# Queries, keys and values from two overlapping ranges of 128 channels instead of two ranges of 96

### What does this kernel compute?

```python
wq_in = fake_quant(w_in)                         # (3*192, 192)
qkv = jnp.einsum('bsd,ed->bse', x, wq_in)        # x = layernorm(h), 3072 tokens x 192
q, k, v = jnp.split(qkv, 3, axis=-1)
...
y = jnp.einsum('bsd,ed->bse', ctx, wq_out)
r = fake_quant(y) + fake_quant(x)
mean = r.mean(axis=(0, 1))
var = r.var(axis=(0, 1))
rn = (r - mean) / jnp.sqrt(var + BN_EPS)
return fake_quant(rn)
```

### What was edited?

XT and the weights `win` take all 128 partitions: the first block holds channels 0 to 127, the second channels 64 to 191, so channels 64 to 127 lie in both. A chain of two matmuls over 96 rows becomes one over 128 rows and one over the 64 rows that are left, in partitions 64 to 127 of the second block or 0 to 63 of the first, by turns. All four wide matmuls of a group's queries and keys come first, then the turning of the next group, then the four narrow ones; ScalarE copies the next group's turned tokens ahead of all queries. The values get the same split. The channel norm takes the same overlapping ranges for its output, its residual and its statistics.

```diff
-        win = sb("win", [HC, 2, 3 * C])
+        win = sb("win", [P, 2, 3 * C])
-        XT = sb("XT", [HC, 2, B * T], F32, lower)
+        XT = sb("XT", [P, 2, B * T], F32, lower)
...
-                load(win[:, :, :], a["w_in"], "win_in")
+                for dst, src in ((win[0:HC, 0, :], a["w_in"][:, 0, :]), (win[HC:P, 0, :], a["w_in"][0:P - HC, 1, :]),
+                                 (win[0:P - HC, 1, :], a["w_in"][64:HC, 0, :]), (win[P - HC:P, 1, :], a["w_in"][:, 1, :])):
+                    load(dst, src, "win_in")
...
-                            mm = pe.transpose(slot(last_slot(g))[0:HC, c, j * P:(j + 1) * P],
-                                              hg[:, g % 2, j, c * HC:(c + 1) * HC], ident[:, :])
+                            mm = pe.transpose(slot(last_slot(g))[:, c, j * P:(j + 1) * P],
+                                              hg[:, g % 2, j, c * 64:c * 64 + P], ident[:, :])
...
-                def queries_keys(g, k):
+                def remaining(odd):
+                    return slice(0, 64) if odd else slice(64, P)
+
+                def query_key_slot(m):
+                    return slot(QK_SLOTS[m // 2])[0:HC, m % 2, 0:GT]
+
+                def queries_keys_wide(g):
 
                     pe.wait_ge(s["xg"], g * 4 + 4)
-                    if g == 0 and k == 0:
+                    if g == 0:
                         pe.wait_ge(s["h1"], END)
-                    if g >= 2:
-                        pe.wait_ge(s["qk_in"], g * 4 - 2 + 2 * k)
-                    for h in range(2):
-                        m = 2 * k + h
-                        for c in range(2):
-                            mm = pe.matmul(slot(QK_SLOTS[k])[0:HC, h, 0:GT], win[:, c, m * HC:(m + 1) * HC],
-                                           XT[:, c, g * GT:(g + 1) * GT],
-                                           start=c == 0, stop=c == 1)
-                        mm.then_inc(s["qk"], 1)
+                    for m in range(4):
+                        if g >= 2 and m % 2 == 0:
+                            pe.wait_ge(s["qk_in"], g * 4 - 2 + m)
+                        pe.matmul(query_key_slot(m), win[:, m % 2, m * HC:(m + 1) * HC],
+                                  XT[:, m % 2, g * GT:(g + 1) * GT], start=True, stop=False, skip_group_check=True)
+
+                def queries_keys_narrow(g):
+                    for m in range(4):
+                        r = remaining(m % 2)
+                        pe.matmul(query_key_slot(m), win[r, 1 - m % 2, m * HC:(m + 1) * HC],
+                                  XT[r, 1 - m % 2, g * GT:(g + 1) * GT], start=False, stop=True, skip_group_check=True
+                                  ).then_inc(s["qk"], 1)
...
-                    for q in range(4):
-                        for c in range(2):
-                            mm = pe.matmul(slot(V4_SLOT)[0:HC, q // 2, (q % 2) * 256:(q % 2) * 256 + C],
-                                           XT[:, c, g * GT + 2 * q * T:g * GT + 2 * (q + 1) * T],
-                                           win[:, c, 2 * C:3 * C], start=c == 0, stop=c == 1)
+
+                    def out(q):
+                        return slot(V4_SLOT)[0:HC, q // 2, (q % 2) * 256:(q % 2) * 256 + C]
+
+                    def tokens(q):
+                        return slice(g * GT + 2 * q * T, g * GT + 2 * (q + 1) * T)
+
+                    turns = ((0, 0), (2, 1), (1, 0), (3, 1))
+                    for q, odd in turns:
+                        pe.matmul(out(q), XT[:, odd, tokens(q)], win[:, odd, 2 * C:3 * C], start=q % 2 == 0, stop=False,
+                                  skip_group_check=True)
+                    for q, odd in turns:
+                        r = remaining(odd)
+                        mm = pe.matmul(out(q), XT[r, 1 - odd, tokens(q)], win[r, 1 - odd, 2 * C:3 * C], start=False,
+                                       stop=True, skip_group_check=True)
                     mm.then_inc(s["v4"], 1)
...
                 for g in range(1, NG):
-                    queries_keys(g, 0)
+                    queries_keys_wide(g)
                     if g + 1 < NG:
                         last_turn(g + 1)
-                    queries_keys(g, 1)
+                    queries_keys_narrow(g)
                     last_values(g)
...
                 for g in range(1, NG):
-                    queries_keys_in(g, 0)
                     if g + 1 < NG:
                         last_turned(g + 1)
+                    queries_keys_in(g, 0)
                     queries_keys_in(g, 1)
                     last_values_in(g)
...
-                            mm = pe.matmul(banks(g)[:, o, :], wout[:, c, o * HC:(o + 1) * HC], part(cT, g)[:, c, :],
+                            mm = pe.matmul(banks(g)[:, o, :], wout[:, c, o * 64:o * 64 + P], part(cT, g)[:, c, :],
                                            start=c == 0, stop=c == 1)
...
-                        for c in range(2):
-                            mm = pe.transpose(pt[:, j * C + c * HC:j * C + (c + 1) * HC],
-                                              RN[:, c, g * GT + j * P:g * GT + (j + 1) * P], identb[0:HC, 0:HC])
+                        tok = slice(g * GT + j * P, g * GT + (j + 1) * P)
+                        pe.transpose(pt[:, j * C:j * C + P], RN[:, 0, tok], identb[:, :])
+                        mm = pe.transpose(pt[:, j * C + P:(j + 1) * C], RN[64:P, 1, tok], identb[64:P, 64:P])
```

More of the change, by code:

```diff
@@ L670, in _ @@
                 last_turn(0)
-                queries_keys(0, 0)
-                queries_keys(0, 1)
+                queries_keys_wide(0)
+                queries_keys_narrow(0)
                 mix_turn(END)
@@ L794, in last_turned @@
                             act.activation(XT[:, c, g * GT:(g + 1) * GT].rearrange("p (b t) -> p b t", t=T)[:, :, t0:t1],
-                                           slot(last_slot(g))[0:HC, c, j0:j1].rearrange("p (b t) -> p b t", t=t1 - t0),
+                                           slot(last_slot(g))[:, c, j0:j1].rearrange("p (b t) -> p b t", t=t1 - t0),
                                            ACT.Copy).then_inc(s["xg"], 1)
@@ L1079, in project_largest @@
                                            apply_absolute_value=True))
-                    v.wait_ge(s["win_in"], 16)
-                    v.tensor_reduce(wmax[0:HC, 0:1], win[:, :, :].rearrange("p c n -> p (c n)"), AX.X, ALU.max,
+                    v.wait_ge(s["win_in"], 64)
+                    v.tensor_reduce(wmax[:, 0:1], win[:, :, :].rearrange("p c n -> p (c n)"), AX.X, ALU.max,
                                     apply_absolute_value=True).then_inc(s["wmaxes"], 1)
@@ L1089, in project_weights @@
                     st.did(v.tensor_copy(SC[:, S_WIN:S_WIN + 1], wmax[:, 2:3]))
-                    one(v.tensor_scalar(win[:, :, :], win[:, :, :], wmax[0:HC, 3:4], MAGIC, ALU.mult, ALU.add))
+                    one(v.tensor_scalar(win[:, :, :], win[:, :, :], wmax[:, 3:4], MAGIC, ALU.mult, ALU.add))
                     st.did(v.tensor_scalar(win[:, :, :], win[:, :, :], -MAGIC, None, ALU.add))
@@ L1422, in _ @@
                         x = XT[:, :, n // 2 * GT:(n // 2 + 1) * GT]
-                        act.activation(x, x, ACT.Identity, scale=SC[0:HC, F_X:F_X + 1], bias=SC[0:HC, F_M:F_M + 1])
+                        act.activation(x, x, ACT.Identity, scale=SC[:, F_X:F_X + 1], bias=SC[:, F_M:F_M + 1])
             @block.vector
@@ L1588, in channel_norm @@
             "rn", "rn_magic", "rn_int", "turned", "added")}
-        Y = LA[0:HC, 0:2 * B * T].rearrange("p (c n) -> p c n", c=2)
-        RN = LA[0:HC, 2 * B * T:3 * B * T].bitcast(BF16).rearrange("p (c n) -> p c n", c=2)
+        Y = LA[:, 0:2 * B * T].rearrange("p (c n) -> p c n", c=2)
+        RN = LA[:, 2 * B * T:3 * B * T].bitcast(BF16).rearrange("p (c n) -> p c n", c=2)
         diag = sb("diag4", [P, P])
@@ L1593, in channel_norm @@
         m = sb("m4", [P, 4])
-        stat = sb("stat4", [HC, 2, NG, 6])
-        mv = sb("mv4", [HC, 2, 2])
-        vr = sb("vr4", [HC, 2])
+        stat = sb("stat4", [P, 2, NG, 6])
+        mv = sb("mv4", [P, 2, 2])
+        vr = sb("vr4", [P, 2])
         def part(x, g):
@@ L1601, in banks @@
         def banks(g):
-            return PS[0:HC, 2 * (g % 3):2 * (g % 3) + 2, 0:GT]
+            return PS[:, 2 * (g % 3):2 * (g % 3) + 2, 0:GT]
         with nc.Block() as block:
@@ L1607, in _ @@
                 gp.wait_ge(s["var"], 1)
-                gp.tensor_tensor(out=vr[:, :], in0=vr[:, :], in1=neghalf[0:HC, 0:2], op=ALU.pow).then_inc(s["rstd"], 1)
+                gp.tensor_tensor(out=vr[:, :], in0=vr[:, :], in1=neghalf[:, 0:2], op=ALU.pow).then_inc(s["rstd"], 1)
             @block.tensor
@@ L1648, in magic @@
                 def magic(x, scale, g, done):
-                    act.activation(part(x, g), part(x, g), ACT.Identity, scale=scale, bias=SC[0:HC, F_M:F_M + 1]
+                    act.activation(part(x, g), part(x, g), ACT.Identity, scale=scale, bias=SC[:, F_M:F_M + 1]
```

(16 more changed lines are left out.)

### Where does the old version spend its time?

The page is one execution under the profiler, slowest core; times in us unless marked ns, Lnnn a source line. Parts: engine busy times, 40 slices in busy tenths (PEclk is TensorE's granted clock), DMA queues, the critical chain, the costliest instruction groups (busy, mean ns, idle before and its releaser), DMA issues. The chain is left out here.

```text
span 964.8 us, 14474 instructions
## 1 busy us (share of the span) xinstructions
PE 735.3 (76%) x5189; PEld 572.9 (59%) x5190; DVE 659.0 (68%) x1182; ACT 459.2 (48%) x767; POOL 270.4 (28%) x224
## 2 busy tenths in 40 slices
PE   4949999999999999999646208620491699999990
PEld 3426677767768577776435107410391599999980
DVE  6899989998988993245585999788819522222225
ACT  3424555556565634344597948772530122222223
POOL 2313324150513230000001830000200366666650
PEclk8558999999999999999855555555555699999995
DMA  7200000000000000000000000000380011111117
GB/s 215 53 25 1 25 1 25 1 25 1 25 1 1 1 1 1 0 1 1 1 1 2 1 0 2 1 1 0 85 283 0 25 60 61 60 62 61 54 39 294
DMA packets 17428, 36.13 MB, mean 37 GB/s; under 512 B 4831, under 2 KB 11751, under 8 KB 17248
## 3 DMA queue, kind: packets, MB, share of 16 engines
q1 hardware_dynamic: 12096, 25.31, 8.4%
q0 software_dynamic: 5280, 10.14, 3.5%
HBM read 25.99 MB, written 10.13 MB: 37 GB/s over the span
## 5 line engine op out<-in xcount | busy, mean ns | idle before, releaser
L2221 ACT ACTIVATE xT<-PS 128x256 f32<-128x256 f32 x55 | 21.1, 383 | 155.9 <-PE PS L2167 155.9
L2194 PE MATMUL PS<-W,hT 128*128 x440 | 80.6, 327 | 0.0
L2270 DVE COPY yb<-PS 128x192 f32<-128x192 f32 x55 | 19.7, 357 | 88.6 <-PE PS L2194 88.6
L2150 POOL DMA_INDIRECT y_rows<-yb,rows_to x55 | 64.4, 1171 | 51.2 <-DVE yb L2270 36.1
L399 POOL TENSOR_TENSOR rs<-vp,neghalf 128x3 f32<-128x3 f32 x16 | 19.5, 1216 | 205.0 <-DVE vp L883 198.1
L2194 PEld LDWEIGHTS PS<-W,hT 128*128 128x128 f32 x440 | 70.2, 190 | 0.1
L572 PE MATMUL PS<-hT,wkf 96*128 96x384 f32 x192 | 65.9, 501 | 1.3 <-ACT hT L764 1.3
L1234 POOL TENSOR_TENSOR LA<-LA,rm 112x1152 f32<-112x1152 f32 x16 | 33.8, 2119 | 115.0 <-DVE rm L1461 115.0
L2144 POOL DMA_INDIRECT xb<-x_rows,rows_from x55 | 53.9, 981 | 40.8 <-POOLq L1821 24.4
L541 PE MATMUL PS<-xf,w 96*128 96x384 f32 x192 | 63.9, 489 | 0.0
L2180 PE MATMUL PS<-xT,Wb 128*128 128x128 f32 x440 | 59.9, 280 | 0.0
(11 more groups left out here) (353 smaller groups left out, 1806.3 us busy)
## 6 DMA issues: line engine op xcount, KB each, us to landing
yk<-y_rows SPq DMA_DIRECT2D x8, 576.0 KB, 7.4
W<-in_w SPq DMA_DIRECT2D x1, 3072.0 KB, 20.4
LA<-in_patches SPq DMA_DIRECT2D x7, 384.0 KB, 3.2
x_rows<-X SPq DMA_DIRECT2D x4, 576.0 KB, 18.8
out_dram<-H SPq DMA_DIRECT2D x4, 576.0 KB, 4.0
hc<-in_text SPq DMA_DIRECT2D x8, 192.0 KB, 2.4
W<-in_w SPq DMA_DIRECT2D x2, 768.0 KB, 9.4
W<-in_w SPq DMA_DIRECT2D x2, 512.0 KB, 13.7
```

Source lines behind the costliest of these rows:

```text
L2150: gp.indirect_dma_start(Y_rows, bass.IndirectOffsetOnAxis(blocks["to"][:, b:b + 1], 0), yb[:, b % 2, :], None, bounds_check=2 * B * T - 1, ...
L2194: mm = pe.matmul(PS[:, 6 + par, 0:C], hT[:, par, m * P:(m + 1) * P], W2[:, bass.ds(e * 4 + m, 1), :].rearrange("p a n -> p (a n)"), start= ...
```

### What were the times without the change?

| | |
|---|---|
| median of 3 runs | 966.12 us (963.08 to 966.35) |
| the profiled execution's own time | 966.58 us, span 964.8 us |
| mean granted TensorE clock | 0.808 of full speed |
| TensorE busy over the span | 735.3 us (76%) |
| VectorE / ScalarE busy | 659.0 us (68%) / 459.2 us (48%) |
| L621 (queries and keys), 128 matmul records from 360.5 to 469.1 us | 484/486/563 ns min/median/max |
| L635 (values), 128 matmul records from 366.4 to 471.9 us | 324/326/328 ns |
| 405 to 476 us, VectorE L1026, L1031 and L1018 | 13.3, 6.6 and 4.7 us busy |
| 405 to 476 us, ScalarE L794 and L808 | 6.9 and 6.3 us busy |
| channel norm (617 to 700 us), TensorE L1622, 32 matmuls | 10.1 us busy, 6.2 us idle before them, waiting for VectorE |
| channel norm, TensorE L1634, 48 transposes | 5.3 us busy, 6.0 us idle before them, waiting for VectorE |

### What was predicted before the run?

TensorE was taken to bound groups 1 to 7: 1.2 us less each, 8.5 us in all, plus up to 1.3 from group 0, less 0.5 at the end, gave 9 us and 957.0 us, range 952.5 to 961.0.

### What happened to the run time?

Faster: a run takes 1.1% less time than it did.

The changed kernel took 954.55 us (median of four, 953.12 to 956.13) against 966.04 us (963.08 to 966.35) of the kernel before in the same comparison: ratio 0.9888, 95% interval 0.986 to 0.9916, so 1.1% faster. The profiled execution took 955.82 us, with a span of 954.0 us.

The account below looks back on a forecast made before the run.

Parts of the forecast that it names:

- What bounds the stage: Groups 1 to 7 of queries, keys and values: TensorE bound at 8.42 us a group; ScalarE and VectorE don't take the lead.
- The channel norm: Channel norm: it waits for VectorE and ScalarE, whose instructions keep their length, so the change gives about 0.
- The price of the narrow matmuls: 64-row matmuls in groups 1 to 7: at the experts' ratio of 0.66, queries and keys 1.7 us, values 0.86 us.
- perfect pairing: Favourable case for the narrow matmuls: a group takes 6.6 us and the time is near 953 us.
- The wide matmuls: 128-row matmuls in a group: half the former time, 2.6 us for queries and keys, 1.3 us for values.
- Turning: Turning in each group: with 128 columns of weights it goes from 0.65 to about 0.74 us.
- The end of the stage: Stage's end: ScalarE gets all queries and keys late, ahead of the last values, giving back about 0.5 us.
- The sum: Whole kernel: all terms together save 9 us, giving 957.0 us.
- group 0: First group of the stage, where TensorE is busy 9 tenths: gives up to 1.3 us more.
- The other side: Narrow matmuls of 384 columns don't pair: a group costs 8.5 us, the time with later copies is 967.5 us.

### Why was the prediction right, and which of its terms weren't?

- **The main cause.** The change is 1.1% faster (954.55 against 966.04 us) because pairs of 64-row matmuls in different halves of TensorE's rows run at the same time. In the stage of queries, keys and values, groups 1 to 7 fall from 8.42 to 7.17 us each. With all narrow matmuls put into one half and all else kept, a group took 9.10 us and the kernel 972.0 us: pairing is worth 1.93 us a group, and without it the new layout is slower than the old one.
- **What bounds the stage: right.** TensorE's matmuls stand back to back at a granted clock of 1.00, and its 10.0 us less of busy time moved the stage's end by 10.1 us (from 474.1 to 464.0 us). ScalarE and VectorE never took the lead (4.2 and 4.5 us busy in a group before, where the prediction said some 4.5 and 4.7, and 3.7 and 4.3 after); with the new order put on the old layout the kernel took 966.51 us against 966.37, so the order had no part in it.
- **The channel norm: right in its sum, one wait overlooked.** I had put it at nothing, because TensorE waits for VectorE there. TensorE got busier by 1.1 us in the output product and idled so much less; VectorE's residual took 1002 ns on 128 partitions and 999 on 96. But the 48 transposes alternate between 128 and 64 rows now. They no longer wait for VectorE and take 9.4 us instead of 8.8, which the slack behind them took up. The stretch over attention and norm is 282.7 us in both traces.
- **The price of the narrow matmuls: right in its sum, wrong in its make-up.** I had read the experts, where eight 64-row records take 0.66 of eight 128-row ones, as a pairing with a lone pass at both ends, and carried over the ratio: 1.7 us for the narrow queries and keys and 0.86 us for the narrow values. They took 1.47 and 0.82. In truth the halves pair completely (1.30 us, half of 2.59), and a fixed 0.16 to 0.17 us stands at each step between 128 and 64 rows. The experts' ratio of 0.66 holds such steps on a short stretch. The last of their eight 128-row records starts at 803.93 us and the first 64-row one at 804.14, 0.21 us later, where the others follow at 0.11:

```profile
803.93 0.28 PE L2180 MATMUL PS<-xT,Wb 128*128 128x128 f32 x1
```

So the 128-row stretch is 0.89 us and 0.10 of a step, and the 64-row one 0.45 (half of 0.89) and 0.20 of the steps at its two ends. A fixed cost was read as a proportion, so the short stretches came out nearly right and the long one 0.2 us too dear. The perfect pairing that the prediction put at 6.6 us a group did come; the steps, which stood in none of its terms, made it 7.17.
- **The wide matmuls: mis-sized.** I gave them the pure time of their columns, 2.6 and 1.3 us. The wide queries and keys took 2.66 us and the wide values 1.47, as they stand next to narrow ones. With every chain closed before the next, so that nearly every matmul follows one of the other kind, the kernel took 988.1 us, and each matmul cost 0.16 us above its columns, at 384 columns and at 192. The narrow ones forecast 0.27 us too long and the wide ones 0.23 too short nearly cancel: that the group came to 7.17 us, where 7.2 was forecast, is luck.
- **Turning: right in its number, by luck.** I had forecast 0.74 us instead of 0.65 for 128 columns of weights instead of 96, from the 0.12 us of a pass in the experts, and 0.12 was the mean of a stretch with part of a step in it. The turning took 0.75 us. But with the wide values put behind it, so that no narrow matmul follows, the same turning with 128 columns takes 0.65 us: the wider weights cost nothing, and the 0.10 us are the first part of the step to the narrow matmuls.
- **The end of the stage: wrong.** I took off 0.5 us for queries and keys that ScalarE copies late. Its last four copies start at 459.15 us and are through at 461.13, before the last values are ready at 462.10, so they delay nothing:

```profile
459.15 1.98 ACT L824 ACTIVATE LA<-PS,wmax 96x384 f32<-96x384 f32 x4 [2.66 <-PE PS L633]
462.10 0.90 ACT L829 ACTIVATE LA<-PS,wmax 96x768 f32<-96x768 f32 x1 [0.98 <-PE PS L657]
```

The last reduction starts 1.9 us after the copy of the last values in both kernels (462.10 and 464.0 us after, 472.22 and 474.1 before).
- **The sum.** The terms of the forecast (8.5 for seven groups, 1.3 for group 0, less 0.5) come to 9.3 us, given as 9. The trace has 10.1 us: 8.9, 1.2 and nothing at the end. The medians differ by 11.5 us, with an interval of 8 to 13.5 us.
- **The other side.** The danger I had named, that the narrow ones don't pair, would have cost more than the 967.5 us I gave it: 972.0 us, since the steps come on top.

One group, from what the runs showed: 8.42 before, less 1.94 by pairing (half of 2.59 and of 1.30), plus 0.67 for four steps of 0.16 to 0.17, gives 7.15 us; measured 7.17. The same count gives the other orders: 9.09 with all narrow matmuls in one half (no pairing, four steps; measured 9.10), and 6.81 with the wide values ahead of all narrow ones (pairing, two steps; measured 6.82).

The Trainium skill, page "TensorEngine Tiling (Array Packing)", section "Key Properties", says that different tiles work independently of each other, and that changing the tiling mode drains the engine. This case's traces agree with the first (eight passes in two halves in 1.30 us besides the step, instead of 2.59), and with the second as far as a fixed cost of 0.16 to 0.17 us stands at every such change.

### What carries over to other kernels?

A product over 192 channels can be had as 128 + 64 rows in overlapping ranges instead of 96 + 96, and gains where TensorE sets the pace, if the 64-row parts use both halves: by its columns, a chain of two matmuls cost 1.5 here instead of 2. (Parts that ran side by side wrote to different PSUM banks here; no run tried the same bank.) Bundle them, since each step between 128 and 64 rows cost 0.16 to 0.17 us whatever the columns: one such step to narrow and back in a group gave 6.82 us, two 7.17, and a step at every matmul 11.10, which was worse than 8.42 without any of it. When a ratio from one place of the profile is carried to another with longer instructions, ask first whether it hides a fixed cost; two stretches of different length tell. And when a stretch is a little longer than its own work asks for, look at what stands on both sides of it before you put the rest down to its shape.

### What did the runs show of the hardware that I had not expected?

- A step between 128-row and 64-row matmuls costs TensorE 0.16 to 0.17 us, the same at 384 and at 192 columns, in both directions. In the profile it stands at no engine's idle time but in the weight loads: those of the wide values in the changed kernel (first fence) start together with the first matmul, after 0.57 us in which none was loaded, while in the kernel before (second fence) the next load starts ahead of its matmul at 469.42 us.

```profile
431.68 1.22 PEld L653 LDWEIGHTS PS<-win,XT 128*96 128x96 f32 x8 [0.57 <-issue]
431.69 1.54 PE L653 MATMUL PS<-win,XT 128*96 128x192 f32 x8
```

```profile
469.10 0.16 PEld L635 LDWEIGHTS PS<-win,XT 96*96 96x96 f32 x1 [0.16 <-issue]
469.42 0.81 PE L635 MATMUL PS<-win,XT 96*96 96x192 f32 x4
```

- By the starts, about half of a step shows ahead of the first matmul of the new kind and half behind it, so each stretch holds a part of the step at either end. The wide queries and keys show it three times in the changed kernel: 2.58 us with no narrow matmul next to them (group 1, 412.56 to 415.14), 2.66 with narrow ones ahead only, and 2.75 in the last group, where no turning follows and narrow ones stand on both sides (455.48 to 458.23). So the 0.07 us there are no cheaper step but the second half of one, and the 0.10 us more of the turning are the first half of the next.
- The two halves are served separately. With the narrow matmuls of queries and keys ordered as two in half A and then two in half B, two records were under way in the first 0.4 us (timeline from 431.0 to 431.1 us, below), and the stretch took 1.47 us as with the halves by turns. The Trainium skill, page "TensorE: Matmul & The Clock Gate", section "The mechanism", has matmuls start and end strictly in program order; for the starts this trace differs, since in that order the second half would have had to wait for three passes of the first (0.97 us), and the measurement decides.

```profile
430.74 0.57 PE L633 MATMUL PS<-XT,win 64*96 64x384 f32 x2
```
